# Eleven instead of ten blocks of the probabilities turned by transfers, in two halves, and outputs completed in other slots

**Profiler page.** One profiled execution on the slowest core, in us unless ns is written; L12 is line 12 of the kernel. 1 busy time (PEld: TensorE's weight loads), 2 busy tenths in 40 slices (PEclk: granted clock), 3 DMA queues, 4 the chain that ended last, 5 costly groups with the idle time before them and its releaser, 6 DMA issues.

```text
span 3310.9 us, 81692 instructions
## 1 busy us (share of the span) xinstructions
PE 3224.7 (97%) x29218; PEld 1967.0 (59%) x29218; DVE 2667.1 (81%) x5034; ACT 2743.1 (83%) x4486; POOL 2537.9 (77%) x2295
## 2 busy tenths in 40 slices
PE   5899999999999999999999999999999999999997
PEld 3565666656566565665656566565665656656554
DVE  6778878787887878878788887878878788787876
ACT  5798988879788798888979888798888979888784
POOL 6468869697786968869697796977869688696975
PEclk9999999999999999999999999999999999999998
DMA  6587778888788887788978788787788877888764
GB/s 184 111 158 163 151 147 175 157 166 154 154 168 150 166 161 161 157 153 167 164 162 154 147 170 160 164 159 153 162 153 169 162 160 153 155 168 162 166 127 105
DMA packets 1586817, 519.94 MB, mean 157 GB/s; under 512 B 1502064, under 2 KB 1534832, under 8 KB 1586416
## 3 DMA queue, kind: packets, MB, share of 16 engines
q1 hardware_dynamic: 1586416, 514.73, 78.8%
HBM read 109.84 MB, written 37.75 MB: 45 GB/s over the span
## 4 chain that ended last, share of the span: by engine, by line
PE 84%; POOL 6%; issue 3%; DMA 2%; DVE 2%; ACT 1%; SPq 1%; POOLq 0%; DVEq 0%; ACTq 0%
PE ps_f L495 34%; PE ps_o L477 20%; PE ps_s L449 20%; PE ps_t L458 11%; POOL p_half L1014 3%; DMA pt<-p_half 2%; POOL norm_t L1030 1%; POOL xt L983 1%; SPq L361 1%; POOL xt L1033 1%; DVE ps_s L623 1%; ACT p_half L876 0%; PE ps_s L495 0%; POOL ot_lo L1002 0%; ACT probs_even L891 0%
## 5 line engine op out<-in xcount | busy, mean ns | idle before, releaser
L623 DVE CUSTOM_DVE_ANT_0 ps_s<-ps_s,mask,score_scale 128x1024 f32<-128x1024 f32 x1024 | 1278.7, 1291 | 309.6 <-PE ps_s L449 306.9
L1014 POOL TENSOR_TENSOR p_half<-probs_even,p_half 128x1280 f16<-128x1280 f32 x256 | 670.1, 2618 | 400.4 <-ACT p_half L876 397.4
L1014 POOL TENSOR_TENSOR p_half<-w_stage,p_half 128x1280 f16<-128x1280 f32 x256 | 672.0, 2625 | 278.0 <-ACT p_half L876 277.9
L477 PE MATMUL ps_o<-pt,v 128*64 128x256 f16 x12288 | 772.8, 275 | 24.1 <-DMA pt<-p_half 12.3
L864 ACT ACTIVATE pt<-ps_t 128x768 f16<-128x768 f32 x512 | 414.5, 810 | 421.9 <-PE ps_t L458 420.8
L477 PEld LDWEIGHTS ps_o<-pt,v 128*64 128x64 f16 x12288 | 636.4, 110 | 214.0 <-issue 193.7
L495 PE MATMUL ps_f<-ht,w_hi 128*128 128x512 f16 x2024 | 644.5, 380 | 0.0
L891 ACT ACTIVATE probs_even<-ps_s,grown_max 128x1024 f32<-128x1024 f32 x512 | 565.8, 1109 | 23.6 <-ACT grown_max L870 1.4
L891 ACT ACTIVATE w_stage<-ps_s,grown_max 128x1024 f32<-128x1024 f32 x512 | 565.8, 1109 | 22.2 <-issue 1.4
L608 DVE TENSOR_TENSOR pt<-ps_t,pt 128x768 f16<-128x768 f32 x512 | 485.0, 947 | 0.8 <-ACT pt L864 0.8
L449 PE MATMUL ps_s<-k_hi,q_lo 64*128 64x512 f16 x2048 | 396.7, 384 | 28.6 <-ACT probs_even L891 19.5
(11 more groups left out here) (120 smaller groups left out, 4970.2 us busy)
## 6 DMA issues: line engine op xcount, KB each, us to landing
w_stage<-in_x SPq DMA_DIRECT2D x128, 256.0 KB, 3.1
inv_b<-inv_rows SPq DMA_DIRECT2D x512, 64.0 KB, 2.7
xt<-in_x SPq DMA_DIRECT2D x124, 256.0 KB, 3.0
out<-xt SPq DMA_DIRECT2D x120, 256.0 KB, 3.1
pt<-p_half SPq DMA_TRANSPOSE x512, 5.0
pt<-in_adj SPq DMA_DIRECT2D x2, 2048.0 KB, 17.7
inv_rows<-inv_turned SPq DMA_DIRECT2D x256, 16.0 KB
w_stage<-in_L_gnn_w_qkv SPq DMA_DIRECT2D x4, 768.0 KB, 8.1
```

Of the source, the lines that this page charges most:

```text
L477: last = nc.tensor.matmul(to[h * HD:(h + 1) * HD], v[:, w // 2, ve, t, col:col + HD], pt[:, c % 2, :, h * TILES + t, pe_, :], start=(t == ...
L623: nc.vector.tensor_tensor_reduce(ps_s[:, h, :], ps_s[:, h, :], mask[:, j, :], score_scale[:], HUGE, ALU.add, ALU.min, neg_max[:, h:h + 1]) ...
L1014: nc.gpsimd.tensor_tensor(p_half[:, g % 2, :, 1, :], blocks[g % 2][:, 0:TURNED, :], p_half[:, g % 2, :, 0, :], ALU.subtract).then_inc(p_sp ...
```

**Old kernel.**

- median time: 3310.62 us
- profiled execution: time, span: 3313.06 us, 3310.9 us
- TensorE busy: 3224.7 us, 97%
- VectorE busy: 2667.1 us, 81%
- ScalarE busy: 2743.1 us, 83%
- GpSimd busy: 2537.9 us, 77%
- GpSimd busy, 1500.0 to 1563.4 us (slots 5 to 14 of a batch): 60.7 of 63.4 us
- DMA queues' share of 16 engines: 78.8%
- waits of TensorE's product with v for a transposing transfer: 12.3 us, 17 times
- mean granted clock of TensorE: 0.993

**Reference program.**

```python
h = jnp.maximum(_layernorm(x), 0.0)
qkv = (h @ w_qkv).reshape(b, n, 3, H, hd).transpose(2, 0, 3, 1, 4)
q, k, v = (qkv[0], qkv[1], qkv[2])
attn = jnp.einsum('bhnd,bhmd->bhnm', q, k) * scale
attn = jnp.where(attn_mask[None, None] == 0, -jnp.inf, attn)
attn = jax.nn.softmax(attn, axis=-1)
o = jnp.einsum('bhnm,bhmd->bhnd', attn, v).transpose(0, 2, 1, 3).reshape(b, n, d)
o = o @ w_proj + b_proj
ln = (o - mu) * jax.lax.rsqrt(var + LN_EPS) * ln_gamma + ln_beta
return x + (o + ln)
```

**Change tried.** Eleven blocks go by transfer and five through TensorE. The low half is made in two instructions, of six and of five blocks, and each has its own transfer. `finish` and the stores have tables of slots of their own. The exponential waits for both instructions of two slots before, as it waited for the one.

```diff
-TURNED = 10
+TURNED = 11
+FINISH_AT = {2: 0, 4: 1, 6: 2, 7: 3, 10: 4, 12: 5, 13: 6, 14: 7}
-STORE_AT = {4: 0, 5: 1, 6: 2, 8: 3, 10: 4, 13: 5, 14: 6, 16: 7}
+STORE_AT = {3: 0, 5: 1, 7: 2, 8: 3, 11: 4, 13: 5, 14: 6, 15: 7}
+def parts_of(g):
+    turned = TURNED
+    return (0, (turned + 1) // 2), ((turned + 1) // 2, turned)
...
             def turn_probs(g):
                 n, a = g // 2, g % 2
-                sp.wait_ge(p_split, g + 1)
                 if n < 2:
                     sp.wait_ge(mask_ready, TILES // 2 * (n + 1))
                 since(sp, heads_ready, n - 1)
-                sp.dma_start(pt[:, n % 2, a, 0:TURNED].rearrange("p t e n -> p (t e) n"),
-                             p_half[:, a].rearrange("p t e n -> p (t e n)"), transpose=True).then_inc(p_turned[a], 16)
+                for part, (i, z) in enumerate(parts_of(g)):
+                    sp.wait_ge(p_split, 2 * g + part + 1)
+                    sp.dma_start(pt[:, n % 2, a, i:z].rearrange("p t e n -> p (t e) n"),
+                                 p_half[:, a, i:z].rearrange("p t e n -> p (t e n)"), transpose=True).then_inc(p_turned[a], 16)
...
-                since(act, p_split, g - 1)
+                since(act, p_split, 2 * (g - 1))
...
             def low_probs(g):
                 pool.wait_ge(p_high, g + 1)
-                since(pool, p_turned[g % 2], 16 * (g // 2))
-                nc.gpsimd.tensor_tensor(p_half[:, g % 2, :, 1, :], blocks[g % 2][:, 0:TURNED, :],
-                                        p_half[:, g % 2, :, 0, :], ALU.subtract).then_inc(p_split, 1)
+                since(pool, p_turned[g % 2], 32 * (g // 2))
+                for i, z in parts_of(g):
+                    nc.gpsimd.tensor_tensor(p_half[:, g % 2, i:z, 1, :], blocks[g % 2][:, i:z, :],
+                                            p_half[:, g % 2, i:z, 0, :], ALU.subtract).then_inc(p_split, 1)
...
-                    if four_ago:
-                        finish(b + four_ago[1], four_ago[0])
+                    if s in FINISH_AT and not first:
+                        finish(b - 1, FINISH_AT[s])
```

More of the change, by code:

```diff
@@ L456, in transposes @@
                 since(pe, pt_ready, g)
-                for i in range(BLOCKS - TURNED):
-                    last = nc.tensor.transpose(ps_t[:, i, :], blocks[g % 2][:, TURNED + i, :], ident[:])
+                turned = parts_of(g)[1][1]
+                for i in range(BLOCKS - turned):
+                    last = nc.tensor.transpose(ps_t[:, i, :], blocks[g % 2][:, turned + i, :], ident[:])
                 last.then_inc(transposed, 1)
@@ L465, in values @@
                     for a in range(2):
-                        pe.wait_ge(p_turned[a], 16 * (n + 1))
+                        pe.wait_ge(p_turned[a], 32 * (n + 1))
                     since(pe, o_scaled, n)
@@ L606, in low_transposed @@
                 c, a = g // 2 % 2, g % 2
+                turned = parts_of(g)[1][1]
                 dve.wait_ge(pt_high, g + 1)
-                nc.vector.tensor_tensor(pt[:, c, a, TURNED:BLOCKS, 1, :], ps_t[:, 0:BLOCKS - TURNED, :],
-                                        pt[:, c, a, TURNED:BLOCKS, 0, :], ALU.subtract).then_inc(pt_ready, 1)
+                nc.vector.tensor_tensor(pt[:, c, a, turned:BLOCKS, 1, :], ps_t[:, 0:BLOCKS - turned, :],
+                                        pt[:, c, a, turned:BLOCKS, 0, :], ALU.subtract).then_inc(pt_ready, 1)
             def grow_max(g):
@@ L863, in copy_transposed @@
                 act.wait_ge(transposed, g + 1)
-                nc.scalar.activation(pt[:, n % 2, a, TURNED:BLOCKS, 0, :], ps_t[:, 0:BLOCKS - TURNED, :],
+                turned = parts_of(g)[1][1]
+                nc.scalar.activation(pt[:, n % 2, a, turned:BLOCKS, 0, :], ps_t[:, 0:BLOCKS - turned, :],
                                      ACT.Copy).then_inc(pt_high, 1)
@@ L874, in high_probs @@
                 act.wait_ge(exp_ready, 2 * g + 2)
-                since(act, p_turned[g % 2], 16 * (g // 2))
-                nc.scalar.activation(p_half[:, g % 2, :, 0, :], blocks[g % 2][:, 0:TURNED, :], ACT.Copy).then_inc(p_high, 1)
+                since(act, p_turned[g % 2], 32 * (g // 2))
+                turned = parts_of(g)[1][1]
+                nc.scalar.activation(p_half[:, g % 2, 0:turned, 0, :], blocks[g % 2][:, 0:turned, :], ACT.Copy).then_inc(p_high, 1)
             def high_heads(n):
@@ L1037, in batch @@
                     g = b * SLOTS + s
-                    prior, two_ago, four_ago = (proj_ago(s, slots, first, last) for slots in (1, 2, 4))
+                    prior, two_ago = proj_ago(s, 1, first, last), proj_ago(s, 2, first, last)
                     if g:
```

**Outcome.** Slower: a run takes 1.2% more time than it did.

The changed kernel takes 3350.77 us (median of 4 runs, 3347.7 to 3352.97) where the kernel before takes 3310.44 us (4 runs). The ratio is 1.0121, with a 95% interval of 1.0103 to 1.0138: 40 us slower. The profiled execution took 3347.7 us, with a span of 3345.6 us.

A forecast was written before the change was run, and what follows sets the result against it. The prediction took TensorE to bound the kernel where the change acts. From 3310.6 us it subtracted 69 us saved there and added 28 us of stalls, about 3270 us; it said 3268 us, in a range of 3244 to 3298.

The forecast's parts named there:

- The saving on TensorE: In each slot's transposes on TensorE: one block fewer is worth 0.135 us a slot, 69 us over 512 slots.
- GpSimd's cost per slot: GpSimd's subtraction: eleven blocks in two instructions take about 3.07 us, 0.45 us more a slot than before.
- GpSimd's backlog behind ScalarE: With the longer subtraction GpSimd falls about 4 to 5 us behind ScalarE by slots 13 to 15; before, up to 2 us.
- The loss: TensorE stalls cost 1.5 to 2 us in each of 16 batches, some 28 us.
- a backlog over 2.5 us stalls it: TensorE needs the pair about 9.5 us after ScalarE's rounding, so a GpSimd backlog over 2.5 us stalls TensorE.
- The landing: The split transfer's second half lands some 3.5 us after issue, about 7.0 us after the subtraction began instead of 7.6.
- The 60.7 of 63.4 us of before: GpSimd's busy time in slots 31 to 14 of the kernel before, read as little room.
- called ScalarE off the chain: ScalarE loses one block in the copies and gains one in the rounding; it is not on the bounding chain of waits.
- The split transfers: Two transfers per pair help a little: issuing costs 0.15 us per tile and almost nothing per transfer.
- The strongest way to the other side: GpSimd's backlog does not drain between batches or DMA queues slow the second half: 6 us a batch, 3337 us; slower: 0.12.

**Why the prediction was wrong.**

The prediction said 3268 us, faster, and the kernel takes 3351 us, slower by 1.21%. The main cause is the eleventh block's subtraction on GpSimd. With that subtraction taken out of the changed kernel, the transfers and all else left, the time was 3290 us, 61 us less; with the block's transfer taken out in its place it was 3335 us, 15 us less. With ten blocks and all the rest of the change it was 3296 us.

- The saving on TensorE was put at 0.135 us a slot, 69 us, by dividing six transposes' 0.81 us by six. Five take 0.70 us: one block is worth 0.11 us, 57 us over 512 slots, and TensorE's busy time fell by 57.1 us. Part of the 0.81 us belongs to the group and stays. The mechanism was right, the size was off by 12 us.
- GpSimd's cost per slot was put at 3.07 us. The two instructions have means of 1.65 and 1.42 us, 3.07 us together, and overlap a little: 3.00 us in the timeline. That was right.
- The first step that failed is GpSimd's backlog behind ScalarE, put at 4 to 5 us by slots 13 to 15. In the timelines of both engines it rises from 0.5 us for slot 0 to 4.1 us for slot 7 and 4.6 us for slot 13 (medians of batches 1 to 14), but that this is the number forecast is luck. The forecast is of a backlog that then stalls TensorE, and these 4.6 us are what is left of it after TensorE had already stalled for 3.0 us in the slots before, in which GpSimd caught up. Without stalls it would be about 7.6 us by slot 13 (an estimate, 4.6 + 3.0).
- The loss was put at 1.5 to 2 us in each of 16 batches, by "a backlog over 2.5 us stalls it". The 2.5 us were about right: 7.6 less 2.5 is 5.1 us, and TensorE had lost 5.0 us by the end of slot 15, by this way and the second one below together (median of batches 1 to 14). The landing, put at 7.0 us after the subtraction began, was near too: in the stalled slot 9 the product with v began 7.4 us after it. But with all that follows a middle batch lost about 8 us over the unstalled pace: 3.7 us in slots 0 to 14, 2.5 us in slots 15 to 18 and 2.2 us in slots 19 to 31.
- The prediction doesn't say how it added up GpSimd's instructions, so where its backlog came out too small stays open; what it lacks is of the size of the short gaps between the instructions, which a sum of busy times leaves out. In slots 0 to 14 GpSimd was busy for 92.9 us, had 2.6 us of such gaps and waited for nothing, so it needed 95.5 us, where TensorE needed 91.8 us and so got 95.5 us. The 60.7 of 63.4 us of before, read as little room, were nearly none: only 0.7 us of the rest was a wait. With the eleventh block's subtraction left out GpSimd had 89.5 us of work there, and the stretch took 92.2 us.
- A second way to TensorE was missing. ScalarE waits for GpSimd's statistics of the next batch in front of its exponentials, and that wait rose from 8.2 to 86.9 us; TensorE's waits for the exponentials rose from 25.3 to 59.2 us, most of it in front of slots 15 to 20. The prediction had GpSimd reach TensorE by the transfers alone, and called ScalarE off the chain. ScalarE was busy for 23.9 of 25.1 us in slots 15 to 18 already before, so there was little room in it for such a wait.
- The split transfers were counted a help. With all eleven blocks in one instruction and one transfer TensorE waited for transfers for 87.3 us instead of 52.9 us, but the time was 3345 us, no different from the changed kernel's within the noise. In slots 19 to 31, where SyncE also issues the transfers of the next batch's rows and where GpSimd had no backlog, the transfers were a cost: 1.9 us of a batch came back when the eleventh block wasn't transferred.
- The strongest way to the other side was put as a backlog of GpSimd that does not drain between batches, or a slower second half, at 6 us lost a batch and 3337 us. The time came out beyond it, at about 8 us a batch, and not quite in this way: the backlog did drain, in every middle batch by slot 16 (0.1 us), and most of the loss was made within slots 0 to 18. The late second half was real in slots 19 to 31. A chance of 0.12 was too low for a case whose engine had 60.7 of 63.4 us busy before 0.4 us a slot was added.

What stays open: the two leavings-out give back 61 and 15 us and were not run together; how much of the loss each would return with the other gone was not tried. Nor was ScalarE's wait for the statistics taken away by itself, so what it cost is known from the waits alone. In slots 15 to 18 the kernel with one block less to subtract still lost 1.7 us of a batch (26.3 us against 24.6). That is not ScalarE's own work: with eleven blocks and the old places of `finish` these slots took 24.7 us with ScalarE busy for 24.0 us. GpSimd was 1.1 us behind for slot 14 there, and 3.3 us in the kernel with one block less to subtract, whose last `finish` stands in slot 14.

The new places of `finish` were worth 9 us with the old ten blocks, and with them in two halves as well the kernel took 3296 us. The block that was added on top cost 55 us.

**What to carry to other kernels.**

Before moving work to an engine with a low mean share, take the stretch in which it is fullest and ask what it waits for there: what is neither busy nor a wait is gaps between its instructions, and no room. Compare what it needs in the stretch after the move, gaps included (here 92.9 + 2.6 us), with the pace that the bounding engine would have, after the move too (91.8 us). If it is more, the loss is the difference over the whole stretch (3.7 us), and slack in the buffers only delays its start. A backlog measured in a kernel that stalls is too small by the stalls. Look also for every place where a third engine waits for the loaded one, as a small instruction behind a long one holds up its reader as surely as the long one's own result; and take the saving of one item of a group from two groups of different size, not by dividing one.

**What the runs showed of the hardware.**

- The time that SyncE takes to issue a transposing transfer goes by its tiles: 8 tiles of 128x128 take 1.27 us, 20 take 3.09 us, 22 take 3.36 us (medians), and two transfers of 12 and 10 tiles took 3.1 to 3.5 us together in most slots (median 3.22 us). Splitting one is nearly free for the issuing engine.
- A second instruction for the same elements costs GpSimd about 0.14 us (3.00 against 2.86 us for 1408 elements a partition, 2.76 against 2.62 us for 1280).
- GpSimd without any wait was busy for 92.9 of 95.5 us: 97% was all it could do with this mix of about 90 instructions.
- TensorE's granted clock was 1.00 of full speed, the upper level of 2.4 GHz, in all stretches shown, stalls of 1 us included, so none of the loss is the clock's.
